# Recurrent products in one PSUM region, with the high half of the state first

### Which function is being tuned?

```python
# x: (64, 128, 512) = batch, time, width; all weights 512 x 512
def step(h, xs):                       # 128 steps, one after the other
    xzt, xrt, xht = xs                 # projections of x, made for all steps
    z = sigmoid(xzt + h @ U_z + vz)
    r = sigmoid(xrt + h @ U_r + vr)
    hh = tanh(xht + r * h @ U + vh)
    h_new = (1.0 - z) * h + z * hh
    return (h_new, h_new)
x = x + block_cumsum(einsum('bsh,oh->bso', gru(cond, x), W) + bias)
x = x + ffn(modulated(x, cond, weight))   # ffn: gate, key, squared relu, value
```

### What was edited?

Before, one matmul with the high weight streams both halves of the state at once (128 columns, into two PSUM regions), and one with the low weight streams the high half (64 columns). After, all three partial products are matmuls of 64 columns into one region. The 32 that need only the high half come first, and the 16 with the low half follow behind a wait of their own, with the high weights loaded a second time: 48 matmuls in place of 32 for a product. VectorE reads PSUM once per gate in place of twice. The high halves are written directly in fp16 by the operation that computes the value (which is done a second time in fp32 for the state and for r\*h), where before they were copied from the fp32 result.

```diff
@@ -124,7 +110,7 @@
         eps = sb("eps", [P, 1])
-        ps_r, ps_z, ps_c = (psum("ps_" + n, [P, 2, KT, B]) for n in "rzc")
+        ps_r, ps_z, ps_c = (psum("ps_" + n, [P, 2, KT, B])[:, 0] for n in "rzc")
         ps_even = [psum(f"ps_even{h}", [P, HALF, N]) for h in range(2)]
         ps_demod = psum("ps_demod", [P, KT, B])
         ps_odd = [psum(f"ps_odd{h}", [P, HALF, N]) for h in range(2)]
@@ -286,31 +271,39 @@
                                        stop=last and k == ks[-1] and i == len(PASSES) - 1, **group)
                 return mm
-            def step_product(ps, w, data, done):
+            def step_product(ps, w, data, lo_ready, n, done):
+                def one(wp, dp, k, m, first=False, last=False):
+                    return pe.matmul(ps[:, m], wt[w][:, wp, k, m * P:(m + 1) * P], data(dp, k),
+                                     start=first, stop=last, skip_group_check=True)
                 for m in range(KT):
-                    rows = slice(m * P, (m + 1) * P)
                     for k in range(KT):
-                        pe.matmul(ps[:, :, m], wt[w][:, 0, k, rows], data(slice(0, 2), k), start=k == 0, stop=False)
-                        mm = pe.matmul(ps[:, 0, m], wt[w][:, 1, k, rows], data(0, k), start=False, stop=k == KT - 1)
+                        one(0, 0, k, m, first=m == 0 and k == 0)
+                        one(1, 0, k, m)
+                pe.wait_ge(lo_ready, n)
+                for m in range(KT):
+                    for k in range(KT):
+                        mm = one(0, 1, k, m, last=k == KT - 1)
                 mm.then_inc(done, 1)
-            def reset_product(s):
-                step_product(ps_r, "u_r", lambda dp, k: hist[:, dp, k, (s - 1) % STEPS], r_acc)
-            def update_product(s):
-                step_product(ps_z, "u_z", lambda dp, k: hist[:, dp, k, (s - 1) % STEPS], z_acc)
+            def last_state(s):
+                return lambda dp, k: hist[:, dp, k, (s - 1) % STEPS]
+            def reset_product(g, s):
+                pe.wait_ge(h_hi, products(g, s))
+                step_product(ps_r, "u_r", last_state(s), h_ready, products(g, s), r_acc)
+            def update_product(g, s):
+                step_product(ps_z, "u_z", last_state(s), h_ready, products(g, s), z_acc)
             def reset_update(g, s):
-                pe.wait_ge(h_ready, steps(g, s) - 1)
-                reset_product(s)
-                update_product(s)
+                reset_product(g, s)
+                update_product(g, s)
             def candidate(g, s):
-                pe.wait_ge(rh_ready, products(g, s))
-                step_product(ps_c, "u_h", lambda dp, k: rh_parts[:, dp, k], c_acc)
+                pe.wait_ge(rh_hi, products(g, s))
+                step_product(ps_c, "u_h", lambda dp, k: rh_parts[:, dp, k], rh_ready, products(g, s), c_acc)
             def by_rows(name, ps, w, data, m):
@@ -458,7 +451,7 @@
                 w = staged(pe, name)
                 for m in range(KT):
                     for k in range(KT):
-                        mm = pe.matmul(ps[:, 0, m], w[:, k, m * P:(m + 1) * P], ys[:, k], start=k == 0, stop=k == KT - 1)
+                        mm = pe.matmul(ps[:, m], w[:, k, m * P:(m + 1) * P], ys[:, k], start=k == 0, stop=k == KT - 1)
                 mm.then_inc(cgate_acc, 1)
@@ -486,10 +479,9 @@
                 by_rows("rproj", ps_even, "w_r", parts(x_parts), m)
             pe.wait_ge(cgate_taken, len(WC))
             weights_split(pe, "u_r")
-            pe.wait_ge(h_ready, 1)
-            reset_product(1)
+            reset_product(0, 1)
             weights_split(pe, "u_z")
-            update_product(1)
+            update_product(0, 1)
             reset_proj(0, range(KT), setup=True)
             weights_split(pe, "u_h")
             candidate(0, 1)
@@ -766,29 +758,26 @@
         @block.vector
         def _(dve):
-            def add_projection(dst, ps, w, name, proj, g, s, acc_sem, part, done):
+            def add_projection(dst, ps, w, name, proj, g, s, acc_sem, done):
                 if s == 0:
                     dve.wait_ge(taken[name], halves(g, 1))
                 dve.wait_ge(acc_sem, products(g, s))
                 i = W16.index(w)
-                dve.scalar_tensor_tensor(dst, ps[:, 1], unscale[:, i:i + 1], at_step(proj, s), ALU.mult, ALU.add)\
-                    .then_inc(part, 1)
-                dve.wait_ge(part, products(g, s))
-                dve.scalar_tensor_tensor(dst, ps[:, 0], unscale[:, i:i + 1], dst, ALU.mult, ALU.add).then_inc(done, 1)
+                dve.scalar_tensor_tensor(dst, ps, unscale[:, i:i + 1], at_step(proj, s), ALU.mult, ALU.add).then_inc(done, 1)
             def reset_pre(g, s):
-                add_projection(rg, ps_r, "u_r", "rproj", rproj, g, s, r_acc, r_part, r_pre)
+                add_projection(rg, ps_r, "u_r", "rproj", rproj, g, s, r_acc, r_pre)
             def reset_mul(g, s):
                 dve.wait_ge(r_sig, products(g, s))
+                dve.tensor_tensor(rh_parts[:, 0], rg, state, ALU.mult).then_inc(rh_hi, 1)
                 dve.tensor_tensor(rg, rg, state, ALU.mult).then_inc(rh_full, 1)
             def reset_split(g, s):
                 n = products(g, s)
+                dve.wait_ge(rh_hi, n)
                 dve.wait_ge(rh_full, n)
-                dve.tensor_copy(rh_parts[:, 0], rg).then_inc(rh_hi, 1)
-                dve.wait_ge(rh_hi, n)
                 dve.tensor_tensor(rh_parts[:, 1], rg, rh_parts[:, 0], ALU.subtract).then_inc(rh_ready, 1)
             def reset(g, s):
@@ -797,10 +786,10 @@
                 reset_split(g, s)
             def update(g, s):
-                add_projection(zg, ps_z, "u_z", "zproj", zproj, g, s, z_acc, z_part, z_pre)
+                add_projection(zg, ps_z, "u_z", "zproj", zproj, g, s, z_acc, z_pre)
             def candidate_pre(g, s):
-                add_projection(hc, ps_c, "u_h", "hproj", hproj, g, s, c_acc, c_part, c_pre)
+                add_projection(hc, ps_c, "u_h", "hproj", hproj, g, s, c_acc, c_pre)
             def blend(g, s):
                 n = steps(g, s)
@@ -808,13 +797,13 @@
                 dve.tensor_tensor(hc, hc, zg, ALU.mult).then_inc(zc_done, 1)
                 dve.wait_ge(zc_done, n)
                 dve.wait_ge(kept_done, products(g, s))
+                dve.scalar_tensor_tensor(hist[:, 0, :, s], hc, STATE_SCALE, kept, ALU.mult, ALU.add).then_inc(h_hi, 1)
                 dve.scalar_tensor_tensor(state, hc, STATE_SCALE, kept, ALU.mult, ALU.add).then_inc(state_done, 1)
-                split_state(s, n)
-            def split_state(s, n):
+                state_low(s, n)
+            def state_low(s, n):
+                dve.wait_ge(h_hi, n)
                 dve.wait_ge(state_done, n)
-                dve.tensor_copy(hist[:, 0, :, s], state).then_inc(h_hi, 1)
-                dve.wait_ge(h_hi, n)
                 dve.tensor_tensor(hist[:, 1, :, s], state, hist[:, 0, :, s], ALU.subtract).then_inc(h_ready, 1)
             def new_state(g, s):
@@ -1015,8 +1004,9 @@
             dve.wait_ge(c_tanh, 1)
             dve.tensor_tensor(hc, hc, zg, ALU.mult).then_inc(zc_done, 1)
             dve.wait_ge(zc_done, 1)
+            dve.tensor_scalar(hist[:, 0, :, 0], hc, STATE_SCALE, None, ALU.mult).then_inc(h_hi, 1)
             dve.tensor_scalar(state, hc, STATE_SCALE, None, ALU.mult).then_inc(state_done, 1)
-            split_state(0, 1)
+            state_low(0, 1)
             largest("u_h")
             split_weight("u_z")
             scale("u_h")
```

More of the change, by code:

```diff
@@ L148, in gru_ffn_kernel @@
         taken = {n: sem(n + "_taken") for n in PRODUCTS}
-        r_part, z_part, c_part = sem("r_part"), sem("z_part"), sem("c_part")
         r_pre, z_pre, c_pre = sem("r_pre"), sem("z_pre"), sem("c_pre")
@@ L641, in condition @@
                 for m in range(KT):
-                    a = act.activation(cond_v[name][:, m], ps[:, 0, m], ACT.Identity, bias=vec[:, b, m:m + 1])
+                    a = act.activation(cond_v[name][:, m], ps[:, m], ACT.Identity, bias=vec[:, b, m:m + 1])
                 a.then_inc(cgate_taken, 1)
```

### What does the profiler show before the change?

How to read it: one execution, slowest core, us unless ns; L and a number is a source line. 1 busy time by engine, 2 the same in 40 slices (tenths; PEclk the granted TensorE clock), 3 DMA queues, 4 the chain that set the end, 5 groups by cost and what they waited for, 6 DMA issues and landing times.

```text
span 2136.2 us, 56691 instructions
## 1 busy us (share of the span) xinstructions
PE 2035.7 (95%) x24616; PEld 2000.0 (94%) x24616; DVE 1363.1 (64%) x2629; ACT 624.5 (29%) x1277; POOL 501.2 (23%) x492
## 2 busy tenths in 40 slices
PE   6669999999999999999999999999999999999997
PEld 6669999999999999999999999999999999999996
DVE  2776666666666666666666666666666666666664
ACT  2332323322223322223322223322232332222332
POOL 1322222212222221222221222221222221222221
PEclk9789999999999999999999999999999999999998
DMA  5200000000000000000000000000000000000000
GB/s 219 80 11 31 31 29 21 18 20 29 29 29 29 10 20 29 29 29 29 10 20 29 29 29 29 10 27 22 29 29 29 20 19 20 29 29 29 29 2 30
DMA packets 29984, 65.61 MB, mean 31 GB/s; under 512 B 3457, under 2 KB 3585, under 8 KB 28162
## 3 DMA queue, kind: packets, MB, share of 16 engines
q1 hardware_dynamic: 29954, 65.17, 8.9%
HBM read 48.38 MB, written 16.78 MB: 31 GB/s over the span
## 4 chain that ended last, share of the span: by engine, by line
PE 76%; DVE 16%; issue 4%; ACT 3%; POOL 1%; DMA 0%; DVEq 0%; SPq 0%; POOLq 0%; ACTq 0%
PE ps_even L284 30%; PE ps_odd L284 26%; PE ps_r L295 6%; PE ps_c L295 4%; PE ps_z L295 4%; DVE scratch L862 3%; PE ps_r L296 3%; DVE hist L816 2%; PE ps_c L296 2%; DVE work L775 2%; PE ps_z L296 2%; DVE hist L818 2%; DVE x_parts L840 1%; DVE b_parts L840 1%; DVE work L778 1%
## 5 line engine op out<-in xcount | busy, mean ns | idle before, releaser
L726 POOL TENSOR_TENSOR work<-work 128x256 f32<-128x256 f32 x127 | 94.1, 741 | 1265.5 <-ACT work L522 1258.1
L522 ACT ACTIVATE work<-work 128x256 f32<-128x256 f32 x254 | 106.0, 417 | 713.9 <-DVE work L778 713.9
L295 PE MATMUL ps_r<-hist,w_u_r 128*128 128x128 f16 x2032 | 194.6, 222 | 58.3 <-DVE hist L818 58.3
L295 PEld LDWEIGHTS ps_r<-hist,w_u_r 128*128 128x128 f16 x2032 | 175.7, 99 | 69.1 <-DVE hist L818 61.2
L284 PE MATMUL ps_even<-x_parts,w_w_r 128*128 128x256 f32 x1536 | 196.0, 288 | 16.5 <-POOL x_parts L718 9.7
L284 PEld LDWEIGHTS ps_even<-x_parts,w_w_r 128*128 128x128 f32 x1536 | 190.3, 196 | 16.9 <-POOL x_parts L718 9.9
L284 PE MATMUL ps_odd<-b_parts,w_key 128*128 128x256 f32 x1536 | 201.3, 288 | 3.1 <-DVE b_parts L840 3.1
L284 PE MATMUL ps_even<-x_parts,w_gate 128*128 128x256 f32 x1536 | 196.6, 284 | 0.0
L284 PE MATMUL ps_odd<-a_parts,w_value 128*128 128x256 f32 x1536 | 196.5, 284 | 0.0
L284 PE MATMUL ps_odd<-x_parts,w_w_z 128*128 128x256 f32 x1536 | 193.8, 286 | 0.0
L295 PE MATMUL ps_c<-rh_parts,w_u_h 128*128 128x128 f16 x2032 | 191.1, 221 | 2.6 <-DVE rh_parts L792 2.6
(11 more groups left out here) (120 smaller groups left out, 3924.6 us busy)
## 6 DMA issues: line engine op xcount, KB each, us to landing
scratch<-x SPq DMA_DIRECT2D x128, 256.0 KB, 3.0
out<-scratch SPq DMA_DIRECT2D x64, 256.0 KB, 2.0
scratch<-raw_c_z SPq DMA_DIRECT2D x1, 1024.0 KB, 7.5
stage_ab<-raw_w_z SPq DMA_DIRECT2D x1, 1024.0 KB, 9.6
scratch<-raw_c_h SPq DMA_DIRECT2D x1, 1024.0 KB, 11.6
stage_ab<-raw_w_h SPq DMA_DIRECT2D x1, 1024.0 KB, 13.5
stage_ab<-raw_c_r SPq DMA_DIRECT2D x1, 1024.0 KB, 4.7
scratch<-raw_u_r SPq DMA_DIRECT2D x1, 1024.0 KB, 6.9
```

Source lines behind the costliest of these rows:

```text
L295: pe.matmul(ps[:, :, m], wt[w][:, 0, k, rows], data(slice(0, 2), k), start=k == 0, stop=False)
L522: act.activation(buf, buf, ACT.Sigmoid).then_inc(done, 1)
L726: pool.tensor_tensor(kept, zg, state, ALU.mult).then_inc(zh_done, 1)
```

### How fast was the old version?

| what | value |
|---|---|
| time, median of 3 runs | 2136.26 us (2133.94 to 2137.76) |
| span of the profiled execution | 2136.2 us |
| TensorE (PE) busy, weight loads (PEld) busy | 95%, 94% |
| VectorE (DVE) busy | 64% |
| ScalarE (ACT), GpSimd (POOL) busy | 29%, 23% |
| matmuls | 24616 |
| mean DMA traffic | 31 GB/s |

### What was predicted before the run?

The prediction took TensorE, 95% busy, as the bound. From 2136 us it took off 31 us and about 3 us for the wait, allowed 0 to 27 us for the third matmul, and said 2106 us, range 2075 to 2165.

### Faster or slower?

The edit cost 0.92% of the run time.

The changed kernel took 2155.19 us (median of 4 runs, 2154.55 to 2159.33), the kernel before 2135.6 us beside it: 1.0092 times as long, 95% interval 1.0078 to 1.0106. It is slower by about 20 us, where a gain of 30 us was forecast.

What follows compares the result with a forecast made beforehand.

Steps and rivals of the forecast that it cites:

- a wait for the new state that goes away: Before a later reset product in each four-step window: TensorE's 1.00 us idle goes, 31 us, plus about 3 us at start.
- the price of a third matmul in each product: On TensorE: three 64-column matmuls replace a pair taking 85 ns, costing 0 to 27 us over 381 products.
- The strongest danger that the prediction named: On TensorE: weight loads no closer than 43 ns, 0.68 us more per product, 259 us over 381, about 2360 us.

### Why was the prediction wrong?

The prediction had two terms: a wait for the new state that goes away (31 us, and about 3 us in the setup), and the price of a third matmul in each product (0 to 27 us). It forecast 2106 us; the 2155 us measured lie in its range of 2075 to 2165 us, but on the slower side. Both terms held; what failed is that the sum had no third term for TensorE's loop of instructions, which is read again at every jump back once its body has grown from 768 to 960 matmuls. The forecast put that at nothing, without a reason. This third term, 43.5 us by the lengths of the windows, is larger than the gain of 25 us that is left without it. The prediction's two terms span 2102 to 2129 us, and it does not say why its range goes on to 2165 us; that the range holds the measured time is luck.

- **The main cause.** In the changed kernel TensorE idled for 39.0 us in 28 pieces of about 1.4 us, each at the jump back from one window to the next, and instruction packets rose from 24 to 282. With TensorE's loop written out, so that the same matmuls run in the same order with no jump, the kernel took 2112.95 us in place of 2155.19 us and the idle times vanished. The kernel before, with two windows in its loop body and nothing else changed, got the same idle times and took 2166.86 us in place of 2138.24 us. So code that has to be loaded at a jump back is both enough for such a loss and needed for it. That the packets are TensorE's loop coming in again follows from their number: 133 of them from 900 to 1860 us, 9 for each window of 64.42 us, where the kernel before had none in that stretch. Their times agree. In the trace's own records, the branch at the end of the changed kernel's loop lasts 3.28 to 3.87 us, against at most 0.24 us in the kernel before; at each of the 28 jumps one packet starts 0.92 to 1.49 us into the branch, and the first matmul follows 1.48 to 1.66 us after that packet has ended. The jump by itself costs nothing visible: with the update and candidate products back in the old form (832 matmuls in the body) the loop jumps as often, with branches of at most 0.24 us, 26 packets in all and no idle time.
- **The wait removed.** It was put at 1.00 us per window, the idle time on the trace. By the lengths of the windows it was worth about 1.16 us. With the loop written out a window lasts 62.92 us; with the eight update and candidate products back in the old form it lasts 62.60 us and nothing waits, so a new product costs 0.040 us more than an old one, 0.48 us for twelve; the window of 63.60 us before fell by 0.68 us although it paid these 0.48 us. The rest beyond 1.00 us is the slow restart: the two products behind the wait took 2.89 us, against 2.74 us elsewhere.
- **The third matmul.** It was forecast at 28.5 to 30 ns for a 64-column matmul with its weight load, read off a single 64-column matmul among wider ones. On the trace of the changed kernel a product of 48 such matmuls takes 1.42 us, 29.6 ns for each. The 0.040 us more per product are 15 us over 381 products, inside the forecast's 0 to 27 us; its sum (2136 less 31 and 3 is 2102, and it says 2106) had room for about 4 us. In these windows the granted clock was 1.00 of full speed. The strongest danger that the prediction named, weight loads no closer than 43 ns, did not come about.
- **The sum as it was.** Per window: -1.16 us for the wait, +0.48 us for the products, +1.50 us for the jump (64.42 less 62.92), together +0.82 us, 23.8 us over 29 windows. The setup gave back 4.6 us and the end 1.5 us, and the 17.7 us left are the difference of the two profiled spans (2136.2 and 2153.9 us). Without the jump's 43.5 us the kernel would have been faster than before, as the run with the loop written out is: by 25 us, where 30 us were forecast.

How long a body may be is known at three lengths only, with one window in the body. Bodies of 1551 instructions (the kernel before) and 1679 (update and candidate products in the old form) stayed loaded: from 900 to 1860 us neither kernel has an instruction packet. At 256 instructions for each packet they are over six packets long. A body of 1935 instructions (960 matmuls, as many weight loads and 15 others) did not stay loaded: 133 packets in that stretch, and an idle time of 1.23 to 1.82 us at each jump of the changed kernel. Where between 1679 and 1935 the limit lies stays open, and no run isolates why this loop takes 9 packets per window, where the same matmuls with the loop written out take 7.5 (115 packets from 900 to 1860 us, a window of 62.92 us).

The gap behind a jump sometimes comes twice. With the loop's code moved by 16 small matmuls more in the setup the kernel took 2193.04 us, with a second gap 75 matmuls behind 24 of its 28 jumps; in the kernel before with two windows in its loop body it stands 59 matmuls behind 12 of 13. The packet records point to a second packet that comes too late: these gaps end 1.20 to 1.57 us and 1.38 to 1.54 us after the second packet behind the jump has ended, much as the first gap ends after the first packet (1.49 to 1.66 us and 1.51 to 1.66 us). This is read from two traces; no run tests it by itself.

### What carries over to other kernels?

Count a loop body's instructions on the engine that bounds the kernel, as well as the time of each: a change that adds instructions can cost little by the matmul (here 0.040 us for each product) and still push the loop out of what stays loaded (here 1679 instructions stayed and 1935 did not). The sign is the count of instruction packets on the page (here 282 against 24) and "issue" ahead of the first instruction of the loop. Applying a change only where a wait ends can then be better than applying it throughout: with only the reset product in the new form the kernel took 2103.84 us, below both the kernel before and the changed kernel with its loop written out.

### What did the runs show of the hardware beyond that?

Loading code in sequence is free here (240 packets without an idle time of TensorE between the windows), and loading the same code behind a jump costs 1.2 to 1.9 us of idle time at the jump. The same loop at another place in the program was slower by 1.2 us per window (65.64 against 64.42 us).
